# Cross-attention and FFN block in fp32 accuracy: the product of silu and up kept in PSUM instead of SBUF

## The diff under test

VectorE writes the product of silu and up to bank j % 2 of ps_d instead of hid, and the cast to h_hi and the subtraction for h_lo read it there. The silu of block n waits for the product of block n - 2 instead of its h_lo, as does the rounding of z (z_hl shares the memory of hid). The product waits until the bank of ps_d is read out: by h_lo of two blocks before, or, for the first two blocks of a batch, by the stores of the last one. The first down matmul waits for h_lo of block 14 (15 blocks) instead of block 0.

```diff
@@ down_phase
                         if i == 0:
-                            pe.wait_ge(hlo_done, b * HC + c + 1)
+                            pe.wait_ge(hlo_done, b * HC + max(c + 1, HC - 1))
@@ high_z
                 if b:
-                    act.wait_ge(hlo_done, b * HC)
+                    act.wait_ge(hid_done, b * HC)
@@ silu
                 if n >= 2:
-                    act.wait_ge(hlo_done, n - 1)
+                    act.wait_ge(hid_done, n - 1)
@@ high_h
-                nc.scalar.copy(cols(h_hi, j * S, S), hid[:, j % 2, :]).then_inc(hhi_done, 1)
+                nc.scalar.copy(cols(h_hi, j * S, S), ps_d[:, j % 2, :]).then_inc(hhi_done, 1)
@@ hidden
                 dve.wait_ge(up_ready, n + 1)
-                nc.vector.scalar_tensor_tensor(out=hid[:, k, :], in0=hid[:, k, :], scalar=cols(hid_sc, j, 1),
+                if j >= 2:
+                    dve.wait_ge(hlo_done, n - 1)
+                elif b:
+                    dve.wait_ge(out_ready, b * TI)
+                nc.vector.scalar_tensor_tensor(out=ps_d[:, k, :], in0=hid[:, k, :], scalar=cols(hid_sc, j, 1),
                                                in1=ps_u[:, k, :], op0=ALU.mult, op1=ALU.mult).then_inc(hid_done, 1)
@@ hidden_low
-                nc.vector.tensor_tensor(cols(h_lo, j * S, S), hid[:, j % 2, :], cols(h_hi, j * S, S),
+                nc.vector.tensor_tensor(cols(h_lo, j * S, S), ps_d[:, j % 2, :], cols(h_hi, j * S, S),
                                         ALU.subtract).then_inc(hlo_done, 1)
```

## What the kernel has to compute

```python
# x, ctx: (4, 512, 512) f32;  W1, W3: (2048, 512);  W2: (512, 2048)
x = x + einsum('emk,enk->emn', q8_1x128(layernorm(x)), q8_128x128(ctx))
z = layernorm(x)
hidden = silu(z @ W1.T) * (z @ W3.T)        # (4, 512, 2048)
x = x + fwht(hidden) @ W2.T                 # fwht: Walsh-Hadamard transform / sqrt(2048)
```

## The kernel as it stood

| what | value |
|---|---|
| median of 3 runs | 620.89 us (618.45, 620.89, 621.1) |
| profiled execution, its own time | 616.2 us |
| its span | 614.4 us |
| PE busy | 568.3 us (92%) |
| DVE busy | 366.3 us (60%) |
| ACT busy | 202.9 us (33%) |
| POOL busy | 109.6 us (18%) |
| 110 to 185 us (most of the first gate phase) | PE 64.44, DVE 65.60 of 75.00 us |
| 185 to 228 us (first down phase) | PE 41.96 of 43.00 us |
| 228 to 268 us (start of the second gate phase) | PE 39.77, DVE 28.90 of 40.00 us |
| 358 to 392 us (start of the third gate phase) | PE 33.88, DVE 24.31 of 34.00 us |
| 487 to 569 us (last gate phase) | PE 82.00, DVE 22.10 of 82.00 us |
| L819, hid from hid and ps_u | x64, mean 744 ns |
| L826, h_lo, from 228 us on | x48, mean 692 ns |
| L826, h_lo, 110 to 185 us | x12, mean 991 ns |
| L556, h_hi from hid | x64, mean 617 ns |
| L470, L463, ACT copies from PSUM | x16 each, mean 590 and 583 ns |

### Its profile

One profiled execution on the slowest core, in us unless ns is written; L12 is line 12 of the kernel. 1 busy time (PEld: TensorE's weight loads), 2 busy tenths in 40 slices (PEclk: granted clock), 3 DMA queues, 4 the chain that ended last, 5 costly groups with the idle time before them and its releaser, 6 DMA issues.

```text
span 614.4 us, 7010 instructions
## 1 busy us (share of the span) xinstructions
PE 568.3 (92%) x2498; PEld 251.9 (41%) x2498; DVE 366.3 (60%) x846; ACT 202.9 (33%) x346; POOL 109.6 (18%) x93
## 2 busy tenths in 40 slices
PE   3788589997789999999999999999999999999997
PEld 1433134442333444444444444444444444444443
DVE  6886948998969947786775038777661022222100
ACT  1864378787453212233213011332221022222000
POOL 2561100333400104451000006440000000000000
PEclk9997699998889999999999999999999999999999
DMA  8999779877810223030003121010013000000000
GB/s 288 313 294 258 190 186 196 187 183 150 198 32 18 53 68 86 17 90 14 1 1 69 52 85 36 9 27 0 1 31 73 34 2 1 0 1 0 18 17 35
DMA packets 91074, 50.92 MB, mean 83 GB/s; under 512 B 69792, under 2 KB 78240, under 8 KB 90528
## 3 DMA queue, kind: packets, MB, share of 16 engines
q1 hardware_dynamic: 82208, 42.09, 27.9%
q10 hardware_dynamic: 8832, 8.39, 4.8%
HBM read 25.30 MB, written 8.39 MB: 55 GB/s over the span
## 4 chain that ended last, share of the span: by engine, by line
PE 55%; DVE 11%; issue 3%; ACT 2%; DMA 1%; POOL 0%; ACTq 0%; DVEq 0%
PE ps_d L421 23%; PE ps_u L377 16%; PE ps_g L377 15%; DVE zb L703 2%; PE ps_x L370 2%; DVE hid L819 1%; DVE mb L706 1%; DVE x_sb L766 1%; ACT h_hi L556 1%; DVE bn L719 1%; DVE h_lo L826 1%; DMA zt<-hid 1%; DVE w2s L831 1%; DVE hid L788 0%; ACT zb L513 0%
## 5 line engine op out<-in xcount | busy, mean ns | idle before, releaser
L377 PE MATMUL ps_g<-zt,w 128*128 128x512 f16 x768 | 179.3, 384 | 8.7 <-DMA w<-wn 7.3
L377 PE MATMUL ps_u<-zt,w 128*128 128x512 f16 x768 | 176.6, 380 | 0.4 <-DVE hid L819 0.4
L421 PE MATMUL ps_d<-w2s,h_hi 128*128 128x512 f16 x512 | 153.4, 382 | 5.4 <-DVE w2s L831 3.6
L377 PEld LDWEIGHTS ps_g<-zt,w 128*128 128x128 f16 x768 | 75.3, 99 | 103.1 <-DMA w<-wn 9.8
L377 PEld LDWEIGHTS ps_u<-zt,w 128*128 128x128 f16 x768 | 74.6, 98 | 93.4 <-DVE hid L819 4.1
L421 PE MATMUL ps_d<-w2s,h_lo 128*128 128x512 f16 x256 | 97.5, 381 | 0.0
L556 ACT CAST h_hi<-hid 128x512 f16<-128x512 f32 x64 | 39.5, 617 | 166.1 <-DVE hid L819 166.1
L819 DVE SCALAR_TENSOR_TENSOR hid<-hid,hid_sc,ps_u 128x512 f32<-128x512 f32 x64 | 47.6, 744 | 74.1 <-PE ps_u L377 73.9
L421 PEld LDWEIGHTS ps_d<-w2s,h_hi 128*128 128x128 f16 x512 | 49.4, 98 | 68.3 <-issue 8.7
L549 ACT ACTIVATE hid<-ps_g,silu_sc 128x512 f32<-128x512 f32 x64 | 43.5, 679 | 97.2 <-PE ps_g L377 97.2
L766 DVE SCALAR_TENSOR_TENSOR x_sb<-ps_x,coef,x_sb 128x128 f32<-128x128 f32 x256 | 69.8, 342 | 7.0 <-PE ps_x L370 7.0
(11 more groups left out here) (88 smaller groups left out, 359.8 us busy)
## 6 DMA issues: line engine op xcount, KB each, us to landing
ring<-in_L_ffn_W_dram SPq DMA_DIRECT2D x32, 256.0 KB, 3.2
ctx_sb<-in_ctx_dram SPq DMA_DIRECT2D x16, 256.0 KB, 3.9
x_sb<-in_x_dram SPq DMA_DIRECT2D x16, 256.0 KB, 4.1
w<-in_L_ffn_W_dram SPq DMA_DIRECT2D x16, 256.0 KB, 6.8
w_mixed_dram<-h_hi ACTq DMA_DIRECT2D x4, 1024.0 KB, 8.9
out_dram<-x_sb SPq DMA_DIRECT2D x16, 256.0 KB, 2.1
h_lo<-w_mixed_dram ACTq DMA_DIRECT2D x2, 1024.0 KB, 5.7
x_sb<-w_mixed_dram ACTq DMA_DIRECT2D x2, 1024.0 KB, 6.5
```

The lines of the kernel that those rows point to most:

```text
L377: last = nc.tensor.matmul(bank, w13[:, w, wt, j * P:(j + 1) * P], zt[:, z, :], start=n == 0, stop=n == 3 * KC - 1)
L421: last = nc.tensor.matmul(ps_d[:, i % 2, :], ht[:, at:at + P], cols(w2s_f16, (2 * c + s) * D, D), start=n == 0, stop=n == 3 * HC - 1)
```

## A guess before measuring

VectorE was taken to bound the first gate phase and TensorE everything from 185 us. The terms -3.4 + 0.6 + 0.5 + 0.3 gave -2.0 us, so 620.9 becomes 618.9 us, within half a per cent.

## Measured

Change in run time: -0.64%.

The changed kernel took 616.9 us (median of 20 runs, 611.72 to 623.81), the kernel before 620.77 us in its 20 runs. The ratio is 0.9936, with a 95% interval of 0.991 to 0.9961: 4.0 us less, between 2.4 and 5.6. The profiled execution of the changed kernel took 617.08 us, its span is 615.3 us.

What follows compares the result with a forecast made beforehand.

Steps and rivals of the forecast that it cites:

- The mechanism: First gate phase: h_lo with two SBUF sources takes 1.70 us beside GpSimd; with one in PSUM, about 0.75 us.
- the product's 0.74 us beside GpSimd as the sign: The product, with one source in PSUM, keeps its 0.74 us beside an equal GpSimd operation; h_lo was expected to do likewise.
- Step that from 185 us on TensorE sets the time: From 185 us TensorE is busy almost without a gap (82.00 of 82.00 us in the last gate phase); VectorE savings cannot pay.
- the term of +0.3 us of new waits in the second and third gate phases: Starts of the second and third gate phases, where VectorE just keeps up: some 0.3 us of new waits.
- Step that the other twelve h_lo of the first gate phase lose 0.05 us each: First gate phase: the twelve h_lo that do not overlap GpSimd get 0.05 us longer each, 0.6 us lost.
- Term of 3.4 us saved in the first gate phase: First gate phase: four h_lo overlapping GpSimd (one of 1.30, three of 1.70 us) fall to about 0.75, saving 3.4 us.
- GpSimd's tail: First gate phase: the end of GpSimd's operation meets the next VectorE operation instead, estimated at 0.5 us lost in all.
- the cast off the path: ScalarE's cast of the product to h_hi was claimed to be off the path; no time was counted for it.
- Absorption of the new wait of the first down matmul: First down phase: waiting for h_lo of block 14 costs 1.1 us, absorbed since following matmuls wait for W2's low halves anyway.
- The looser waits as off the path: The looser waits of silu were claimed to be off the path; no time was counted for them.
- The way to the slower side: First gate phase: PSUM writes cost 0.1 to 0.2 us in 16 blocks, overlap only moves; 3 us lost, about 623 us.

## Looking back

### Why the prediction was right in its sum, and where its steps were wrong

The forecast was 618.9 us, 2.0 us less, and the kernel took 616.9, 3.9 us below its neighbour's 620.77 (ratio 0.9936, 0.991 to 0.9961). The traces show 2.95 us from the first gate matmul to the last store (529.49 to 526.54 us). The rest, about 1 us, lies within the interval of the ratio and isn't assigned to anything. That the sum came this near is partly luck. It forecast 2.3 us saved in the first batch and 0.3 us lost in the second and third gate phases; the traces show 1.28 us saved in the first and 1.59 us in the other two. Its margin of half a per cent, 3.1 us, is also wider than the gain that it forecast.

**Main cause, shown.** h_lo used to read two SBUF tiles, and it and GpSimd's elementwise operations held each other up; with one source in PSUM it runs beside them. In the first gate phase it took 1.70 us beside GpSimd before and 0.68 us after. With every wait of the change kept but the product in an SBUF tile, h_lo was 1.70 us again and the kernel took 620.0 us beside 619.63 (ratio 0.9993, 0.9964 to 1.0023). In the first gate phase the part from h_lo of block 4 to that of block 9, at a granted clock of 1.00 throughout, took 30.96 us before, 29.71 changed and 30.95 with the product in SBUF, so the clock isn't the cause. With GpSimd's operations cut to 32 of 512 columns, the product in SBUF or in PSUM gave 522.86 and 522.61 us from the first gate matmul to the last store, 0.25 us apart instead of 2.95. The cast, which is 33 ns shorter from PSUM, can account for an estimated 0.2 us of the 0.84 us of the second gate phase (seven blocks). The Trainium skill, "SBUF — State Buffer", section "Who interferes with whom", says that a VectorE instruction with two SBUF inputs contends with a GpSimd instruction that reads SBUF, that one with at most one SBUF input outside the 2-port modes doesn't, and that issue order decides who blocks. This case's traces agree with all three: 1.70 us against 0.68, the product with one SBUF source at 0.74 us beside GpSimd, and both orders.

**The mechanism was named rightly** in the first gate phase: h_lo, its partner, and the product's 0.74 us beside GpSimd as the sign that one PSUM source is enough.

**Step that from 185 us on TensorE sets the time, so that nothing done to VectorE can pay there: wrong**, and with it the term of +0.3 us of new waits in the second and third gate phases. They lost 0.84 and 0.75 us, 1.59 us together. Two things were misread. PE's busy share was taken for the absence of waits: 39.77 of 40.00 us. But the up projections started 0.33, 0.22 and 0.12 us late one after another, and only 0.17 us of that was printed as idle. And the h_lo mean of 692 ns from 228 us on was taken to say that there were no collisions there. There h_lo came first and GpSimd was the one held up (qb 1.67 instead of 1.27 us), which came back to VectorE in a later operation: once in one with two SBUF sources (1.75 instead of 1.38 us), and in three blocks in a small one with a single SBUF source (0.41 instead of 0.17 us). With that, VectorE's round of a block took 5.32 us where TensorE's takes 5.18; in the changed kernel it takes 5.04. 85.47 us is the floor of these gate phases: every kernel measured stands on it except those in which h_lo reads two SBUF tiles beside GpSimd's full operations.

**Step that the other twelve h_lo of the first gate phase lose 0.05 us each: wrong in size.** The price of h_lo from PSUM was taken from another form of operation (744 ns); it is 691 ns, as alone from SBUF. The 0.6 us was not lost.

**Term of 3.4 us saved in the first gate phase: right at h_lo, too large at the end.** The four long rows (1.30 and three of 1.70 us) became 0.68 to 0.69 us, 3.7 us in all. Of it 0.6 us went back to GpSimd's tail at the wn operations, 1.60 instead of 1.40 us in three blocks (forecast: 0.5 us). But the first batch gained only 1.28 us. In blocks 3, 5, 7 and 9 the cast stands behind a 1.90 us square of W2 on ScalarE. In block 7 VectorE, now faster, waits for it 1.03 us, none before; in blocks 3 and 9 it waited as long before (0.77 and 1.91 us). With the squares cut short in both kernels, the gain from h_lo of block 4 to that of block 9 was 2.06 us instead of 1.25, by one trace of each kernel. The prediction had put the cast off the path. It is off the path in most blocks, not in that one.

**Absorption of the new wait of the first down matmul: right.** TensorE waited 4.00 us for h_lo of block 14 instead of 2.84 us for W2, the down phase started at the same distance from the first gate matmul (97.31 and 97.34 us), and the pause of 0.78 us further on, for W2's low halves from VectorE, is gone.

**The looser waits as off the path: right.** With silu and the rounding of z back on their old waits it took 526.33 us from the first gate matmul to the last store, 526.54 us with the looser ones, and the ratio 0.9947 (0.9919 to 0.9975).

**The way to the slower side**, 0.1 to 0.2 us more for writing the product to PSUM, did not come: it cost 8 ns (744 to 752 ns).

### What to carry to other kernels

Where VectorE and GpSimd work side by side, look for VectorE operations with two SBUF sources and ask whether one source could stay in PSUM; a bank that is idle in that phase pays for it. A collision shows in either row, depending on who came first, so a VectorE mean that looks clean doesn't clear it: look at GpSimd's durations and at the VectorE operations behind, those with one SBUF source too (0.41 instead of 0.17 us here). And read the start-to-start distance of equal groups of matmuls, not PE's busy share, to see whether TensorE waits; 0.1 to 0.3 us late starts hide in the modelled ends.

### What the runs showed of the hardware that was not expected

- VectorE's f32 subtraction of 128x512 took 691 ns with its first source in PSUM and 692 ns with it in SBUF, while the product and the stores, which have a source in PSUM too, take 744 to 752 ns.
- Writing 128x512 f32 to PSUM instead of SBUF cost VectorE 8 ns (744 to 752). ScalarE's cast from PSUM is 584 ns against 617 ns from SBUF.
- GpSimd pays as well as VectorE: its 128x512 operation was 1.27 us beside h_lo from PSUM and 1.67 us when h_lo with two SBUF sources had started 0.15 us ahead of it.
- A VectorE operation with a single source in SBUF isn't always spared. TENSOR_SCALAR 128x512 (mb) took 1.37 to 1.38 us in four of its sixteen rows of the second gate phase, before and after, and 0.43 us in all sixteen once GpSimd's operations were cut short.
- With GpSimd's operations cut, the first batch was 141.0 to 141.3 us instead of 144.97, so 3.7 to 4.0 us of it still go with GpSimd's work, partly in collisions of the wn operations, which have two SBUF sources (1.75 us in four of them in the changed kernel, 0.75 in all with the cut). How much of that collisions alone cost wasn't tried.
